# Rank products ahead of the last scores, two weight low parts on VectorE, and four result buffers in an attention and expert kernel

## What was changed

- The rank products of the first routing are issued ahead of the last transposed scores instead of behind the last mixes; of the routing steps, the gate weights now come ahead of the tile base.
- The low parts of the last two weight chunks are computed by VectorE from the raw weights, ahead of the last contexts, instead of by GpSimd between gathers; ScalarE leaves out the scaled copy in place for those two.
- The output product of batch 6 goes behind the first expert product, that of batch 7 behind the expert product of block 2; the residual, statistics and norm steps of VectorE, and silu and high parts of ScalarE, move with them.
- The second routing is cut into smaller pieces over one more block, and its table comes one block later.
- From block 8 on there are four result buffers (two are the halves of `xn2`) instead of two; the last `h_high` goes ahead of a `gate`.

```diff
--- before.py
+++ after.py
@@ -185,7 +185,7 @@
         hh = carve(region_w, F)
         hT = [[carve(region_w, F, F16) for _ in range(2)] for _ in range(2)]
         yb = [carve(region_w, D) for _ in range(2)]
-        yo = [sb(f"y_out_{i}", [P, D], F32) for i in range(2)]
+        yo = [sb(f"y_out_{i}", [P, D], F32)[:, :] for i in range(2)] + [xn2[:, t, :] for t in range(TT)]
 
         def rt(name, n=NT * E, dt=F32):
             return sb("rt_" + name, [P, n], dt)
@@ -282,6 +282,9 @@
         def attn_out(b):
 
             return pb if final(b) else rout
+
+        def place(i):
+            return i % 4 if i >= WIDE else i % 2
 
         def has(n):
 
@@ -442,6 +445,10 @@
             def split_chunk(b, buf):
                 act.wait_ge(w_in[buf], (b + 1) * 16)
                 raw = region_w[:, buf * WE:(buf + 1) * WE]
+                if final(b) and buf > 0:
+                    act.activation(w_hl[HI][:, bass.ds((b * WC + buf) * WE, WE)], raw, ACT.Copy,
+                                   scale=WS).then_inc(whi_done, 1)
+                    return
                 act.activation(w_hl[HI][:, bass.ds((b * WC + buf) * WE, WE)], raw, ACT.Copy, scale=WS)
                 act.activation(raw, raw, ACT.Copy, scale=WS).then_inc(whi_done, 1)
 
@@ -584,25 +591,30 @@
 
             def gate(i, q, q4):
                 act.wait_ge(y_done, i + 1 + CREDIT)
-                if begun((i - 1) * 16):
+                if i >= WIDE + 4:
+                    act.wait_ge(added, (i - 3) * 16)
+                elif i >= WIDE + 2:
+                    act.wait_ge(x2h_done, B)
+                elif i >= 2:
                     act.wait_ge(added, (i - 1) * 16)
-                act.activation(yo[q][:, :], yb[q], ACT.Copy, scale=wslot[:, q4:q4 + 1]).then_inc(yo_done, 1)
+                act.activation(yo[place(i)], yb[q], ACT.Copy, scale=wslot[:, q4:q4 + 1]).then_inc(yo_done, 1)
 
             ctx_high(B - 2, 1)
             turn_out(0, 0)
             turn_out(1, 1)
+            silu(0)
             ctx_high(B - 1, 0)
             ctx_high(B - 1, 1)
-            silu(0)
+            turn_out(2, 0)
             h_high(0, 0)
-            turn_out(2, 0)
             silu(1)
-            x2_high(B - 2)
 
             for i in range(2, BLOCKS - 1):
                 h_high(i - 1, (i - 1) % 2)
                 turn_out(i + 1, (i + 1) % 2)
                 silu(i)
+                if i == 2:
+                    x2_high(B - 2)
                 if i == 3:
                     x2_turn_out(B - 2)
                     x2_high(B - 1)
@@ -614,8 +626,8 @@
             h_high(LAST - 1, (LAST - 1) % 2)
             gate(LAST - 2, LAST % 2, (LAST - 2) % 4)
             silu(LAST)
+            h_high(LAST, LAST % 2)
             gate(LAST - 1, (LAST - 1) % 2, (LAST - 1) % 4)
-            h_high(LAST, LAST % 2)
             gate(LAST, LAST % 2, LAST % 4)
 
 
@@ -715,7 +727,7 @@
                                         bass.IndirectOffsetOnAxis(ap=idx_g[:, i:i + 1], axis=0),
                                         ).then_inc(xg_in[q], 16)
 
-            def add_rows(i, q):
+            def add_rows(i):
                 pool.wait_ge(yo_done, i + 1 + CREDIT)
                 if i > 0:
                     pool.wait_ge(added, i * 16)
@@ -723,7 +735,7 @@
                 known = EARLY_T * P if i < EARLY else N
                 pool.indirect_dma_start(out_flat[0:known, :],
                                         bass.IndirectOffsetOnAxis(ap=idx_s[:, i:i + 1], axis=0),
-                                        yo[q][:, :], None, bounds_check=known - 1, oob_is_err=False,
+                                        yo[place(i)], None, bounds_check=known - 1, oob_is_err=False,
                                         compute_op=ALU.add).then_inc(added, 16)
 
             combine(0)
@@ -733,22 +745,20 @@
             pool.wait_ge(idx_done, 4)
             gather(0, 0)
             gather(1, 1)
-            w_low(B - 1, 1)
-            w_low(B - 1, 2)
             gather(2, 2)
             gather(3, 3)
             add_bo(B - 1)
             gather(4, 0)
+            gather(5, 1)
             rstd(B - 2, var2, ve2, rs2, rstd2)
-            gather(5, 1)
+            gather(6, 2)
             x2_low(B - 2)
-            gather(6, 2)
             rstd(B - 1, var2, ve2, rs2, rstd2)
-            add_rows(0, 0)
+            add_rows(0)
             x2_low(B - 1)
 
             for i in range(1, BLOCKS):
-                add_rows(i, i % 2)
+                add_rows(i)
                 if i == LATE_TOP + 1:
                     combine(1)
                 if i + 6 == EARLY:
@@ -901,6 +911,20 @@
                     pe.wait_ge(xT_done, B)
                 pe.transpose(maxT[g], mx[:, 4 * g:4 * g + 4, :].rearrange("p h t -> p (h t)"),
                              cst[:, C_ID:C_ID + P]).then_inc(mt_mm, 1)
+
+            def tile_ranks(part):
+
+                first, last = PARTS[part]
+                n = (last - first) * E
+                left = both[:, first * E:last * E].rearrange("p (j e) -> p e j", e=E)
+                bank = table_bank[part]
+                pe.wait_ge(route_v[part], R_TOP2)
+                if part == 0:
+                    pe.wait_ge(mrow_done, B * HG)
+                else:
+                    pe.wait_ge(logit_done, B)
+                pe.matmul(bank[:, 0:n], tri16[:, :], left, start=True, stop=True)
+                pe.matmul(bank[:, n:2 * n], one16[:, :], left, start=True, stop=True).then_inc(route_mm, 1)
 
             pe.wait_ge(setup_v, SETUP_MASKS)
 
@@ -938,6 +962,8 @@
                     scores_t(b, 0, q)
                 if has(b - 1) and not final(b):
                     o_mul(b - 1)
+                if final(b):
+                    tile_ranks(0)
                 if has(b):
                     pe.wait_ge(shift_in[1], (b + 1) * 16)
                     pe.wait_ge(exp_done, b * HG + 1)
@@ -947,20 +973,6 @@
 
             steps(pe, step)
 
-
-            def tile_ranks(part):
-
-                first, last = PARTS[part]
-                n = (last - first) * E
-                left = both[:, first * E:last * E].rearrange("p (j e) -> p e j", e=E)
-                bank = table_bank[part]
-                pe.wait_ge(route_v[part], R_TOP2)
-                if part == 0:
-                    pe.wait_ge(mrow_done, B * HG)
-                else:
-                    pe.wait_ge(logit_done, B)
-                pe.matmul(bank[:, 0:n], tri16[:, :], left, start=True, stop=True)
-                pe.matmul(bank[:, n:2 * n], one16[:, :], left, start=True, stop=True).then_inc(route_mm, 1)
 
             def token_table(part):
 
@@ -1020,7 +1032,6 @@
                     pe.wait_ge(y_done, i + CREDIT)
                 else:
                     pe.wait_ge(x1_done, B)
-                    pe.wait_ge(wlo_done, WC * B)
                 split_mm(yp[i % 2 if i >= APART else 0], lambda a, k: hT[q][a][:, k * P:(k + 1) * P],
                          lambda c, k: w_hl[c][:, bass.ds(at + (2 * WE + k * D), D)],
                          FT).then_inc(y_mm, 1)
@@ -1035,21 +1046,21 @@
             at = {}
             mix(B - 1, 0, (B - 1) % 2)
             mix(B - 1, 1, (B - 1) % 2)
-            tile_ranks(0)
             token_table(0)
             pe.wait_ge(idx_done, 4)
             loaded = load_offsets(0)
             turn_in(0, 0, 1)
             turn_in(1, 1, 1)
+            pe.wait_ge(wlo_done, WC * B)
+            gv_mul(0, 0, at[0])
             o_mul(B - 2)
-            pe.wait_ge(wlo_done, WC * B - 1)
-            gv_mul(0, 0, at[0])
             gv_mul(1, 1, at[1])
-            o_mul(B - 1)
+            turn_in(2, 2, 1)
             turn_h(0)
-            turn_in(2, 2, 1)
             for i in range(2, BLOCKS - 1):
                 gv_mul(i, i % 2, at[i])
+                if i == 2:
+                    o_mul(B - 1)
                 if i == 4:
                     r_mul(B - 2)
                 if i == 6:
...
@@ -1370,25 +1381,28 @@
                 dve.scalar_tensor_tensor(out=base[:, :], in0=far[:, :], scalar=FAR, in1=base[:, :],
                                          op0=ALU.mult, op1=ALU.add).then_inc(rv, 1)
 
-            def positions(part, after):
+            def selected(part, k, after):
 
                 tiles = (EARLY_T, NT)[part]
-                rv, n = route_v[part], TOPK * tiles
+                rv, oh = route_v[part], (oh1, oh2)[k]
                 cut = slice(0, tiles * E)
+                dve.wait_ge(rv, after + 2 * k)
+                dve.tensor_tensor(eq[:, cut].rearrange("p (j e) -> p j e", e=E),
+                                  oh[:, cut].rearrange("p (j e) -> p j e", e=E),
+                                  base[:, cut].rearrange("p (e j) -> p j e", e=E), ALU.mult).then_inc(rv, 1)
+                dve.wait_ge(rv, after + 1 + 2 * k)
+                dve.tensor_reduce(pos[:, k * tiles:(k + 1) * tiles],
+                                  eq[:, cut].rearrange("p (j e) -> p j e", e=E), AX.X, ALU.add).then_inc(rv, 1)
+
```

(64 more changed lines are left out.)

## The program it belongs to

```python
# x, ctx_1024: (8, 256, 256) f32; 8 heads of 32; 8 experts, top 2; DFF = 512
x = x + tanh(g_xattn) * attention(layernorm(x), ctx_1024)   # causal, projections Wq Wk Wv Wo with biases
xt = layernorm(x).reshape(-1, 256)                          # 2048 tokens
gout = xt @ Wg.T
topv, topi = top_k(gout, 2)
w = softmax(topv, axis=-1)
comb = einsum('tke,tk->te', one_hot(topi, 8), w)
g = einsum('th,efh->etf', xt, W1) + b1[:, None, :]
v = einsum('th,efh->etf', xt, W2) + b2[:, None, :]
eo = einsum('etf,ehf->eth', silu(g) * v, W3) + b3[:, None, :]
out = einsum('eth,te->th', eo, comb)
x = x + tanh(g_ffn) * out.reshape(x.shape)
```

## Baseline

| | |
|---|---|
| median of 3 executions | 401.99 us (400.14 to 402.87) |
| the profiled execution's own time | 400.67 us |
| its span | 398.8 us |
| PE, DVE, ACT, POOL busy | 314.6, 277.8, 205.6, 211.6 us |
| first and last scatter issued (39 of them) | 206.9 and 389.2 us |
| a scatter, issue to landing (median) | 3.8 us |
| from one scatter's start to the next, where neither the routing nor the end disturbs (267.90 to 272.46 us) | 4.6 us |
| the output product of batch 6 | 184.8 to 187.1 us |
| a gather, issue to landing (median) | 2.9 us |
| biases, 5120 KB in 3 loads, issued | 157.3 to 163.9 us |

### Its profile

One profiled execution on the slowest core, in us unless ns is written; L12 is line 12 of the kernel. 1 busy time (PEld: TensorE's weight loads), 2 busy tenths in 40 slices (PEclk: granted clock), 3 DMA queues, 4 the chain that ended last, 5 costly groups with the idle time before them and its releaser, 6 DMA issues. The chain is left out here.

```text
span 398.8 us, 8861 instructions
## 1 busy us (share of the span) xinstructions
PE 314.6 (79%) x2892; PEld 218.2 (55%) x2892; DVE 277.8 (70%) x603; ACT 205.6 (52%) x336; POOL 211.6 (53%) x164
## 2 busy tenths in 40 slices
PE   1676978887887976415799998999999999999720
PEld 0454656675755754203466665666666666666410
DVE  3563889797989968497696779876666666666510
ACT  3257579686796976303255464354444544444310
POOL 6044749575675854118244554566655555655331
PEclk9969899899999999855999999999999999999975
DMA  7957264846665584931123333333433223233300
GB/s 245 269 189 167 100 198 135 198 143 178 173 185 160 194 202 139 366 120 54 44 79 66 56 55 55 56 56 53 62 62 58 30 56 56 45 53 49 36 4 0
DMA packets 29253, 44.35 MB, mean 111 GB/s; under 512 B 6592, under 2 KB 23104, under 8 KB 28832
## 3 DMA queue, kind: packets, MB, share of 16 engines
q1 hardware_dynamic: 21728, 34.38, 28.9%
q0 software_dynamic: 7488, 9.48, 14.8%
HBM read 29.06 MB, written 9.37 MB: 96 GB/s over the span
## 5 line engine op out<-in xcount | busy, mean ns | idle before, releaser
L724 POOL DMA_INDIRECT out<-y_out,scatter_rows x39 | 62.5, 1601 | 73.8 <-DMA out<-y_out,scatter_rows 31.9
L771 PE MATMUL ps<-ffn_w_hi,xn 128*128 x312 | 99.8, 382 | 1.0 <-ACT xn L583 1.0
L771 PE MATMUL ps<-ffn_w_hi,region_w 128*128 x312 | 58.7, 276 | 2.9 <-DVE region_w L1520 2.9
L771 PE MATMUL ps<-ffn_w_lo,xn 128*128 x156 | 59.6, 382 | 0.0
L643 POOL TENSOR_TENSOR ffn_w_lo<-region_w,ffn_w_hi 128x1024 f16<-128x1024 f32 (+1 forms) x24 | 51.6, 2154 | 11.2 <-ACT region_w L446 11.1
L714 POOL DMA_INDIRECT region_x<-token_rows,gather_rows x39 | 42.2, 1082 | 27.4 <-DVE gather_rows L1437 10.2
L1507 DVE SCALAR_TENSOR_TENSOR region_w<-ps,region_a 128x512 f32<-128x512 f32 x78 | 50.2, 686 | 0.0
L771 PEld LDWEIGHTS ps<-ffn_w_hi,xn 128*128 128x128 f16 x312 | 30.8, 99 | 34.6 <-issue 2.3
L577 ACT ACTIVATE region_w<-ps 128x512 f16<-128x512 f32 x39 | 23.2, 595 | 48.9 <-PE ps L1012 48.9
L589 ACT ACTIVATE y_out<-region_w,slot_gate 128x256 f32<-128x256 f32 x39 | 19.8, 507 | 48.5 <-DVE region_w L1525 38.5
L771 PE MATMUL ps<-ffn_w_lo,region_w 128*128 x156 | 43.1, 276 | 0.0
(11 more groups left out here) (167 smaller groups left out, 709.3 us busy)
## 6 DMA issues: line engine op xcount, KB each, us to landing
region_w<-in_wffn SPq DMA_DIRECT2D x24, 512.0 KB, 4.3
region_a<-region_q SPq DMA_DIRECT2D x48, 128.0 KB, 3.5
region_a<-in_bffn SPq DMA_DIRECT2D x2, 1920.0 KB, 9.1
region_a<-in_y SPq DMA_DIRECT2D x8, 256.0 KB, 3.7
out<-region_x SPq DMA_DIRECT2D x8, 256.0 KB, 4.8
token_rows<-x2h SPq DMA_DIRECT2D x8, 256.0 KB, 2.2
region_x<-in_x SPq DMA_DIRECT2D x1, 1792.0 KB, 11.3
region_a<-in_bffn SPq DMA_DIRECT2D x1, 1280.0 KB, 9.3
```

The source lines that it names most:

```text
L724: pool.indirect_dma_start(out_flat[0:known, :], bass.IndirectOffsetOnAxis(ap=idx_s[:, i:i + 1], axis=0), yo[q][:, :], None, bounds_check=k ...
L771: mm = pe.matmul(dst, left(a, k), right(c, k), start=(n == 0), stop=(n == 3 * kts - 1))
```

## On the chip

The edit saved 3.2% of the run time.

The changed kernel took 389.1 us, median of 4 executions (387.13 to 391.46), against 402.3 us for the kernel before beside it. The ratio is 0.968, 95% interval 0.962 to 0.975: 12.7 us of 402 us less, 10 to 15.3 us by the interval. The profiled execution took 387.13 us, with a span of 385.2 us.

The account below looks back on a forecast made before the run. The end is set by when the first expert block starts and by the pace of GpSimd's result scatters. Gains of 6 + 1.5 - 0.7 + 1.3 = 8.1 us give 393.8 us, range 389.5 to 398.5 us.

Parts of the forecast that it names:

- The first gather waits for the gate store, not for the indices: Start: the gate store lands about 175.0 us, behind the bias loads; first gather near 176 us instead of 177.7 us, 1.7 us.
- Low parts off GpSimd: Start: a small VectorE operation took 3.89 us beside GpSimd's low parts; VectorE now does them for about 2.6 us in its wait.
- The output product of batch 6: Start: its 2.3 us no longer stand before the first expert product, which moves from 187.3 us to about 181 us.
- the sum of the start, 6 us: Way to the first scatter: net gain of earlier gather, moved low parts and moved output products, 6 us.
- the move of the second output product: Start: this product moves behind block 2 without vanishing, 1.3 us.
- Spreading the second routing, 1.5 us less 0.7 us: Scatter pace: spreading over more blocks gives back 1.5 us; indices one block later may hold gather and scatter for 0.7 us.
- Four result buffers, 1.3 us in the last blocks: Last blocks: four result buffers save waits, 1.3 us.
- the two routing terms: Scatter pace in the second routing: 1.5 us back from spreading it, 0.7 us lost to later indices.
- The strongest rival: First blocks: loaded VectorE and late indices stall GpSimd, 8.1 us lost plus 2 us, 404 us; within 1% 0.13, slower 0.04.

## Review

### Why the prediction was right in direction and 5 us short

The main cause of the 12.7 us (402 to 389.1 us) is that the chain of expert blocks starts earlier: in the two profiled executions the first result scatter began 48.45 us behind the top-two step of the first routing before and 39.77 us after, 8.7 us less, while the 38 intervals behind it lost 3.6 us. In three other traces with the same start the scatter began 41.6 to 41.9 us behind it, so the start is worth 6.5 to 8.7 us. With the whole start put back in its old order the kernel took 396.66 us, ratio 0.991 (0.987 to 0.995), so by the ratios the start is 2.2% of the time, and all that remains 0.9%. The prediction had the direction and this cause, 393.8 us with a range of 389.5 to 398.5 us; the measured median of 389.1 us lies 0.4 us under it. Point by point:

- **The first gather waits for the gate store, not for the indices.** Right for the changed kernel. The routing chain restarted 4.8 us sooner behind the top-two step and the indices came 5.8 us sooner, yet the first gather gained 3.2 us, and its wait (13.72 us of idle time) is put down to the store in the trace. In the kernel before it was put down to the indices. With the rank products alone put back it began as early as with them ahead (16.45 us against 16.05 to 17.94 us). The gain was 1.7 us in the forecast; the traces spread from 1.4 to 3.2 us.
- **Low parts off GpSimd.** Right: put back alone, they lengthened the way from the first gather to the first expert product from 4.8 to 6.8 us (394.29 us in all, ratio 0.983). Together with the late rank products and the output product ahead they held a context step of VectorE for 3.89 us with TensorE behind it, and the way was 9.57 us, exactly as in the kernel before; that kernel took 393.62 us. But the held step cost little beyond the low parts themselves: put back singly the three gave 0.45, 2.0 and 2.5 us, together 4.7 us. The Trainium skill, page "SBUF — State Buffer", section "SBUF: two separate sides", says that VectorE with two inputs in SBUF and a GpSimd operation that reads SBUF share a port pair that is locked for a whole instruction, so that "the other fully blocks". The traces agree with the blocking, and it lasted over both GpSimd operations in a row: that step (0.38 to 0.53 us where no GpSimd arithmetic was beside it) ended 0.29 us behind the two low parts of 4.2 us, at 184.70 us after 184.41 us in the kernel before, and at 184.34 us after 184.05 us with the three parts put back.
- **The output product of batch 6.** Right: ahead of the first expert product it costs 2.5 to 2.6 us at a granted clock of 0.5, behind it 1.3 us at full clock. Put back alone it delayed the first product by 2.5 us. A part is paid back: the first expert product now runs in the slow stretch itself and took 4.7 to 5.3 us, after 4.1 us.
- **The failed step: the sum of the start, 6 us, in which the move of the second output product gained nothing.** The forecast set it down as work that does not vanish (1.3 us). It left out the waits that the old place made: TensorE stood 1.83 us for the last context step and 1.03 us for transposed rows between the first and the third expert product. Behind the first product, the distance to the first scatter was 15.50 us with the old order (kernel before, and whole start put back) and 13.97 us with the new one: 1.5 us, of which 0.9 us are less waiting of TensorE and 0.6 us less of its work in that stretch. In the changed kernel it is 14.20 us, though the output product of batch 6 lies in it too, so 1.3 us of the start come from there. The other stretches of the start are near the forecast: 4.7 us from first gather to first product (4.6 us forecast), and 0.6 to 1.2 us lost in the first product. The first gather is the one that varies: the 8.7 us of the profiled execution hold 1.5 us more of it than forecast.
- **Spreading the second routing, 1.5 us less 0.7 us.** About right, as far as one trace can show it. From scatter 0 to scatter 8 it took 42.22 us before and 40.56 us after (39.92 to 40.70 us in the seven other runs with the finer cut). With the old cut put back it took 41.92 us, and one interval of 6.00 us was back, as 5.98 us before. The later indices cost 0.2 to 1.4 us at scatter 12 (4.89 to 6.07 us after 4.71 us). With the old cut the kernel took 391.86 us, ratio 0.971 against 0.968, with intervals of 0.7%, so the net in the time stays open.
- **Four result buffers, 1.3 us in the last blocks.** The size was right, and the buffers were not needed for it. With two buffers and the new order the kernel took 389.5 us and the last five intervals were the same, 21.53 us and 21.54 us. With the last high part of h behind its old wait as well, it took 391.59 us, and the interval before the last scatter rose from 4.32 us to 5.53 us. So the order in ScalarE's program is enough for the 1.4 us. Whether the buffers alone would be enough too, with the old order, was not tried.
- **What was in no term.** From scatter 0 to scatter 33 the changed kernel took 157.2 us, 2.2 us less than the 159.4 us before, where the two routing terms had 0.8 us; seven other traces had 155.8 to 157.3 us. One visible part is the first interval, 6.54 us before, where GpSimd had waited 2.62 us for a landing, and 5.05 us after; with the old order in another run it was 4.78 us. Why it was long in the one trace before stays open. So the 12.3 us of the traces are the forecast's 8.1 us, 2.7 us more at the start, 1.4 us more in these intervals and 0.1 us at the end. Of the 2.7 us, 1.5 us may be luck of that execution: traces with the same start spread by 2.2 us at the first scatter.

The strongest rival, that the loaded start and the late indices eat the gain, was real in one place (0.2 to 1.4 us at scatter 12) and was not seen elsewhere.

### What to carry to other kernels

When a piece of work is moved, count the waits that its old place made, before and behind it, beside its own duration: a product that must be done anyhow costs least where its inputs are long ready, and most where the engine stands in front of it (here the move was worth 1.5 us, though the work stayed). Before crediting a step with its lead, look for what else the next step waits for (here a store behind 5 MB of bias loads). When several orders feed one chain, put them back together as well as one by one, and cut the way into stretches between two events: stretches that repeat within 0.03 us show a part of 0.5 us where the kernel's time shows nothing under 3 us. And look at the very end of an engine's in-order program for work that stands behind a wait for a transfer: moving it ahead of the wait gave 1.4 us here.

### What the runs showed of the hardware

- One VectorE operation of two SBUF inputs took 3.89 us beside two GpSimd operations of 2.1 us each, and did not get in between them; 0.39 us alone. Beside GpSimd's 1.3 us addition the same step once took 1.19 us.
- The store of 48 KB behind the bias loads took 7.4 to 11.5 us to land, where the same kind of store later in the kernel before took 1.8 us; the DMA share stood at 0.99 to 1.03 from 160 to 170 us in that kernel.
- The same first expert product took 3.26 us at a granted clock of 0.92 and 5.08 us at 0.59.
- With the same code, the granted clock over 80 to 95 us was 1.00 in one execution and 0.89 in another, and the top-two step came between 157.2 and 162.7 us. That is the largest spread between executions that these traces show; that the clock makes it is not shown.
